# First stage of a two-layer transformer kernel on Trainium2: layer norm tile by tile, root on GpSimd, values in four PSUM banks

### What is the reference?

```python
x = L0_attn_x                                     # (8, 2048, 1024) float32
xn = _layernorm(x, axis=-1)                       # (x - mean) / sqrt(var + 1e-5)
# in _L0_attn_ref:
qkv = xn @ Wqkv.T + bqkv
q, k, v = jnp.split(qkv, 3, axis=-1)
# in _L0_ffn_ref:
scores = jnp.einsum('bld,d->bl', xn, w_router)
_, top_idx = jax.lax.top_k(scores, k)
...
x = x + _L0_attn_ref(xn, ...) + _L0_ffn_ref(xn, ...)
```

### What was edited?

- The tiles are taken one by one. For each, GpSimd raises the variance to the power -0.5 (`tensor_tensor` with `ALU.pow`), VectorE does the Newton step (four operations on 128x1) and forms minus mean times inverse root, and ScalarE writes the normalised tile by one `activation`. VectorE scores the tile before in between.
- GpSimd's queue asks for the value weights only once tiles 0 and 1 of x have landed; the projection, the bias and `wnat` are asked for between later roots. The relative table is asked for behind tile 5 and no longer ahead of x.
- TensorE multiplies the tile two places back (was four); values alternate between banks 2, 3 and 4, 5. The first `fold`, which writes banks 4 and 5, waits for the last value copy.
- A slot of x is free again once it is both scored and normalised.

```diff
--- before.py
+++ after.py
@@ -242,7 +242,7 @@
 
     dv = sem("dv_chain"); ac = sem("act_chain")
 
-    d_st = sem("d_stats"); a_rs = sem("a_rstd"); d_xn = sem("d_xn"); d_sc = sem("d_score"); p_tr = sem("p_tr"); a_xt = sem("a_xt")
+    d_st = sem("d_stats"); g_rs = sem("g_rstd0"); d_rs = sem("d_rstd0"); a_n0 = sem("a_xn0"); d_sc = sem("d_score"); p_tr = sem("p_tr"); a_xt = sem("a_xt")
     p_v = sem("p_v"); d_v = sem("d_v"); d_on = sem("d_ones"); d_scp = sem("d_scp"); d_rk = sem("d_rank"); d_ab = sem("d_ab")
     p_pb = sem("p_pb"); a_pb = sem("a_pb"); p_f = sem("p_fold"); a_f = sem("a_fold"); p_qk = sem("p_qk"); a_qk = sem("a_qk")
     a_rel = sem("a_rel")
@@ -265,14 +265,16 @@
     def sync_prog(e):
         for nm, hh in (("ident_bf", ident_bf), ("ident_f32", ident_f32), ("tri3", tri3)):
             e.dma_start(out=hh[:], in_=Hd[nm].ap()).then_inc(cst, 16)
-        e.dma_start(out=relf, in_=Hd["rel"].ap()).then_inc(rel_ld, 16)
         for t in range(NT):
             if t == 2:
                 e.dma_start(out=wr_b, in_=rep("w_router")).then_inc(wr_ld, 16)
+            if t == 6:
+                e.dma_start(out=relf, in_=Hd["rel"].ap()).then_inc(rel_ld, 16)
             if t == 4:
                 e.dma_start(out=bvb, in_=rep("bv")).then_inc(bt_ld, 16)
             if t >= 8:
                 e.wait_ge(d_sc, t - 7)
+                e.wait_ge(a_n0, t - 7)
             e.dma_start(out=xin[t % 8], in_=x_r[t]).then_inc(x_ld[t % 8], 16)
         e.dma_start(out=boutb, in_=rep("bout")).then_inc(bt_ld, 16)
         e.dma_start(out=bq1, in_=Hd["bqk1_col"].ap()).then_inc(b1_ld, 16)
@@ -344,13 +346,27 @@
 
 
     def gpsimd_prog(e):
+        e.memset(mh1, -0.5).then_inc(g_z, 1)
+        e.wait_ge(g_z, 1)
+        e.wait_ge(x_ld[1], 16)
         for j in range(4):
             e.dma_start(out=wv0[:, 2 * j:2 * j + 2, :], in_=wv_r[:, 2 * j:2 * j + 2, :]).then_inc(wv_ld, 16)
+
+        def rs(t):
+            e.wait_ge(d_st, t + 1)
+            e.tensor_tensor(rs0[:, t:t + 1], varE[:, t:t + 1], mh1, ALU.pow).then_inc(g_rs, 1)
+
+        for t in range(8):
+            rs(t)
         e.dma_start(out=projbd, in_=Hd["proj_bd"].ap()).then_inc(pj_ld, 16)
         e.dma_start(out=bqkb[:], in_=Hd["bqk_col"].ap()).then_inc(pj_ld, 16)
-        for f in range(16):
-            if f >= 4:
-                e.wait_ge(p_f, 2 * (f - 4) + 2)
+        for t in range(8, NT):
+            rs(t)
+            if t % 2 == 1:
+                f = (t - 9) // 2
+                e.dma_start(out=wnat[f], in_=wnat_r[f + 8]).then_inc(wn_ld[f], 16)
+        for f in range(4, 16):
+            e.wait_ge(p_f, 2 * (f - 4) + 2)
             e.dma_start(out=wnat[f % 4], in_=wnat_r[(f + 8) % 16]).then_inc(wn_ld[f % 4], 16)
         e.wait_ge(p_v, 32)
         e.dma_start(out=wblk, in_=wblk_r).then_inc(wb_ld, 16)
@@ -432,7 +448,6 @@
         e.wait_ge(p_qk, 64)
         for b in range(2):
             e.memset(kvbf[b], 0.0).then_inc(g_z, 1)
-        e.memset(mh1, -0.5).then_inc(g_z, 1)
         e.wait_ge(g_z, 3)
         e.wait_ge(d_ks, NT - 1)
         kscol(1)
@@ -458,7 +473,7 @@
 
     def tensor_prog(e):
         def tr0(t):
-            e.wait_ge(d_xn, t + 1)
+            e.wait_ge(a_n0, t + 1)
             if t >= 2:
                 e.wait_ge(a_xt, t - 1)
             for ci in range(8):
@@ -468,10 +483,10 @@
         def v0(t):
             e.wait_ge(a_xt, t + 1)
             for hf in range(2):
-                if t:
-                    e.wait_ge(d_v, 2 * (t - 1) + hf + 1)
+                if t >= 2:
+                    e.wait_ge(d_v, 2 * (t - 2) + hf + 1)
                 for ci in range(8):
-                    i = e.matmul(bank(2 + hf), xnT[:, ci, t * 128:(t + 1) * 128], wv0[:, ci, hf * 512:(hf + 1) * 512],
+                    i = e.matmul(bank(2 + 2 * (t % 2) + hf), xnT[:, ci, t * 128:(t + 1) * 128], wv0[:, ci, hf * 512:(hf + 1) * 512],
                                  start=(ci == 0), stop=(ci == 7))
                 i.then_inc(p_v, 1)
 
@@ -501,17 +516,18 @@
         e.wait_ge(cst, 48)
         for t in range(NT):
             tr0(t)
-            if t == 4:
+            if t == 2:
                 e.wait_ge(wv_ld, 64)
-            if t >= 4:
-                v0(t - 4)
-        for t in range(NT - 4, NT):
+            if t >= 2:
+                v0(t - 2)
+        for t in range(NT - 2, NT):
             v0(t)
         e.wait_ge(pj_ld, 32)
         e.wait_ge(a_xt, NT)
         for f in range(16):
             i = e.matmul(bank(0)[:, f:f + 1], projbd[:, f % 8, :], bqkb[:, (f + 8) % 16:(f + 8) % 16 + 1], start=True, stop=True)
         i.then_inc(p_pb, 1)
+        e.wait_ge(d_v, 32)
         fold(0)
         for f in range(16):
             if f == 0:
@@ -861,18 +877,20 @@
             dst = kpT if f < 8 else qpT
             e.activation(dst[:, f % 8, tb * 512:(tb + 1) * 512], bank(6 + j % 2), AF.Relu, bias=bqp[:, f:f + 1]).then_inc(a_qk, 1)
 
-        for g in range(5):
-            if g < 4:
-                e.wait_ge(d_st, g + 1)
-                a(e.activation(lnv[:, 4 * g:4 * g + 4], varE[:, 4 * g:4 * g + 4], AF.Ln))
-                prev()
-                e.activation(rs0[:, 4 * g:4 * g + 4], lnv[:, 4 * g:4 * g + 4], AF.Exp, scale=-0.5).then_inc(a_rs, 1)
-            if g == 0:
+        def n0(t):
+            e.wait_ge(d_rs, t + 1)
+            if t >= 2:
+                e.wait_ge(p_tr, t - 1)
+            e.activation(xst[t % 2], xin[t % 8], AF.Identity, bias=lnv[:, t:t + 1], scale=rstd[:, t:t + 1]).then_inc(a_n0, 1)
+
+        for t in range(NT + 1):
+            if t < NT:
+                n0(t)
+            if t >= 1:
+                xt_ev(t - 1)
+            if t == 8:
                 e.wait_ge(rel_ld, 16)
                 e.activation(relb, relf, AF.Exp).then_inc(a_rel, 1)
-            if g:
-                for j in range(4):
-                    xt_ev(4 * (g - 1) + j)
         e.wait_ge(p_pb, 1)
         e.copy(bqp, bank(0)[:, 0:16]).then_inc(a_pb, 1)
         e.wait_ge(a_pb, 1)
@@ -907,7 +925,7 @@
 
         def kvb(t):
             if t == 0:
-                e.wait_ge(g_z, 2)
+                e.wait_ge(g_z, 3)
             e.wait_ge(p_kv, t + 1)
             if t:
                 e.wait_ge(p_cx, 3 * t)
@@ -998,55 +1016,50 @@
 
         v65h = v65.rearrange("p t (h w) -> p t h w", w=VW)
         e.memset(v65h[:, :, :, 64:66], 1.0).then_inc(d_on, 1)
-        e.wait_ge(wr_ld, 16)
-        d(e.tensor_reduce(sumw, wr_b, AX.X, ALU.add))
 
         def v_ev(t):
             if t == 0:
                 e.wait_ge(bt_ld, 16)
             for hf in range(2):
                 e.wait_ge(p_v, 2 * t + hf + 1)
-                e.tensor_tensor(v65h[:, t, hf * 8:(hf + 1) * 8, 0:64], bank(2 + hf).rearrange("p (h w) -> p h w", w=64),
+                e.tensor_tensor(v65h[:, t, hf * 8:(hf + 1) * 8, 0:64], bank(2 + 2 * (t % 2) + hf).rearrange("p (h w) -> p h w", w=64),
                                 bvb[:, hf * 512:(hf + 1) * 512].rearrange("p (h w) -> p h w", w=64), ALU.add).then_inc(d_v, 1)
 
-        for g in range(5):
-            if g < 4:
-                for j in range(4):
-                    t = 4 * g + j
-                    e.wait_ge(x_ld[t % 8], 16 * (t // 8 + 1))
-                    if t >= 2:
-                        prev()
-                    b = bst[:, (t % 2) * 12:(t % 2) * 12 + 12]
-                    d(e.bn_stats(b[:, 0:6], xin[t % 8][:, 0:512]))
-                    d(e.bn_stats(b[:, 6:12], xin[t % 8][:, 512:1024]))
+        for t in range(NT + 2):
+            if t < NT:
+                e.wait_ge(x_ld[t % 8], 16 * (t // 8 + 1))
+                if t >= 2:
                     prev()
-                    d(e.bn_aggr(mv[:, 2 * t:2 * t + 2], b))
+                b = bst[:, (t % 2) * 12:(t % 2) * 12 + 12]
+                d(e.bn_stats(b[:, 0:6], xin[t % 8][:, 0:512]))
+                d(e.bn_stats(b[:, 6:12], xin[t % 8][:, 512:1024]))
                 prev()
-                mvg = mv[:, 8 * g:8 * g + 8].rearrange("p (t k) -> p t k", k=2)
-                e.tensor_scalar_add(varE[:, 4 * g:4 * g + 4], mvg[:, :, 1], 1e-5).then_inc(d_st, 1)
-            if g:
-                q = slice(4 * (g - 1), 4 * (g - 1) + 4)
-                e.wait_ge(a_rs, g)
-                d(e.tensor_mul(nt16[:, q], rs0[:, q], rs0[:, q]))
+                d(e.bn_aggr(mv[:, 2 * t:2 * t + 2], b))
                 prev()
-                d(e.tensor_mul(nt16[:, q], nt16[:, q], varE[:, q]))
+                e.tensor_scalar_add(varE[:, t:t + 1], mv[:, 2 * t + 1:2 * t + 2], 1e-5).then_inc(d_st, 1)
+            if 1 <= t <= NT:
+                u = t - 1
+                if u:
+                    e.wait_ge(d_sc, u)
+                else:
+                    e.wait_ge(wr_ld, 16)
+                e.scalar_tensor_tensor(junk1, xin[u % 8], 1.0, wr_b, ALU.mult, ALU.mult,
+                                       accum_out=sraw[:, u:u + 1]).then_inc(d_sc, 1)
+            if t < NT:
+                c = slice(t, t + 1)
+                e.wait_ge(g_rs, t + 1)
```

(26 more changed lines are left out.)

### What does the profiler show before the change?

How to read it: one execution, slowest core, us unless ns; L and a number is a source line. 1 busy time by engine, 2 the same in 40 slices (tenths; PEclk the granted TensorE clock), 3 DMA queues, 4 the chain that set the end, 5 groups by cost and what they waited for, 6 DMA issues and landing times.

```text
span 2243.2 us, 31802 instructions; the slowest of 8 cores (2215.9 to 2243.2 us)
## 1 busy us (share of the span) xinstructions
PE 2053.8 (92%) x10762; PEld 894.3 (40%) x10762; DVE 1124.2 (50%) x1949; ACT 818.2 (36%) x990; POOL 184.2 (8%) x230
## 2 busy tenths in 40 slices
PE   0479958988989999999998999999999999999999
PEld 0234425544423333333322444444444444444444
DVE  3555166655359877777777113123333333333333
ACT  1115424443158888888887110110110110110110
POOL 1000033432000000000000000000000000000000
PEclk9999979999999999999999999999999999999999
DMA  8202611242172012101131442242252252242203
GB/s 182 68 24 38 90 49 67 76 104 57 47 205 47 1 46 47 46 1 47 37 38 18 80 55 29 29 57 29 38 76 38 38 76 38 38 76 38 38 10 150
DMA packets 99354, 127.31 MB, mean 57 GB/s; under 512 B 22144, under 2 KB 71680, under 8 KB 99072
## 3 DMA queue, kind: packets, MB, share of 16 engines
q0 software_dynamic: 79888, 54.80, 19.0%
q1 hardware_dynamic: 19312, 70.48, 9.3%
HBM read 163.08 MB, written 16.98 MB: 80 GB/s over the span
## 4 chain that ended last, share of the span: by engine, by line
PE 72%; ACT 9%; DVE 8%; issue 5%; DMA 4%; POOL 1%; SPq 1%; DVEq 0%; ACTq 0%; POOLq 0%
PE ps L813 30%; PE ps L828 15%; ACT arena L986 9%; PE ps L747 5%; PE ps L497 5%; PE ps L736 3%; DMA arena<-x 3%; PE ps L722 3%; PE ps L474 3%; PE ps L648 3%; PE ps L610 2%; DVE arena L1280 2%; PE ps L598 1%; DMA arena<-x_d 1%; DVE arena L1309 1%
## 5 line engine op out<-in xcount | busy, mean ns | idle before, releaser
L813 PE MATMUL ps<-arena 128*128 128x512 bf16 x3072 | 679.4, 385 | 0.0
L986 ACT ACTIVATE arena<-ps 128x1024 bf16<-128x1024 f32 x512 | 510.7, 1025 | 78.6 <-PE ps L736 45.9
L813 PEld LDWEIGHTS ps<-arena 128*128 128x128 bf16 x3072 | 304.2, 99 | 373.9 <-issue 48.8
L896 ACT ACTIVATE arena<-ps 128x512 bf16<-128x512 f32 x192 | 114.6, 597 | 837.8 <-PE ps L813 837.7
L1309 DVE TENSOR_TENSOR arena<-arena 128x1024 bf16<-128x1024 bf16 x512 | 346.0, 688 | 107.6 <-ACT arena L986 105.5
L828 PE MATMUL ps<-arena 128*128 128x512 bf16 x1536 | 334.3, 380 | 0.0
L747 PE MATMUL ps<-arena 128*65 128x512 bf16 x1024 | 311.9, 391 | 23.6 <-DVE arena L1280 12.9
L1340 DVE TENSOR_TENSOR arena<-arena,ps 128x512 bf16<-128x512 bf16 x128 | 88.0, 688 | 297.1 <-PE ps L813 297.1
L1353 DVE TENSOR_TENSOR arena<-arena,ps 128x512 f32<-128x512 f32 x192 | 132.0, 688 | 198.8 <-PE ps L828 198.8
L828 PEld LDWEIGHTS ps<-arena 128*128 128x128 bf16 x1536 | 150.7, 98 | 182.6 <-issue 5.7
L736 PE MATMUL ps<-arena 64*128 64x512 bf16 x1024 | 200.2, 387 | 13.0 <-DVE arena L1272 9.0
(11 more groups left out here) (143 smaller groups left out, 1452.4 us busy)
## 6 DMA issues: line engine op xcount, KB each, us to landing
arena<-x SPq DMA_DIRECT2D x32, 512.0 KB, 4.6
arena<-erel_d SPq DMA_DIRECT2D x16, 992.0 KB, 10.0
x_d<-arena SPq DMA_DIRECT2D x16, 512.0 KB, 2.8
arena<-x_d SPq DMA_DIRECT2D x16, 512.0 KB, 16.2
arena<-cmb_d SPq DMA_DIRECT2D x16, 512.0 KB, 8.7
arena<-gate_w POOLq DMA_DIRECT2D x16, 512.0 KB, 12.3
arena<-up_w POOLq DMA_DIRECT2D x16, 512.0 KB, 14.6
arena<-down_w POOLq DMA_DIRECT2D x16, 512.0 KB, 16.2
```

The costliest lines, as they stand in the source:

```text
L813: m = e.matmul(bank(2 * (i % 3) + which), w[:, ci, (k % 2) * 128:(k % 2 + 1) * 128], xnT[:, ci, tb * 512:(tb + 1) * 512], start=(ci == 0), ...
L896: e.activation(sg[i % 4], bank(2 * (i % 3)), AF.Silu).then_inc(a_si, 1)
L986: e.activation(attn[s % 4], ps[:, (s % 2) * 1024:(s % 2) * 1024 + 1024], AF.Exp).then_inc(a_ex, 1)
```

### How long did it take before?

| | before |
|---|---|
| time, median of 3 runs | 2235.15 us (2231.62 to 2236.91) |
| the profiled execution, its own time | 2244.72 us |
| its span, slowest core (all cores 2215.9 to 2243.2) | 2243.2 us |
| busy: PE, DVE, ACT, POOL | 2053.8, 1124.2, 818.2, 184.2 us |

### What did the forecast say?

The first stage, where VectorE and TensorE take turns, was taken as the bound; paced by VectorE's sum per tile it would end near 124 us, not 160.5, so 2235 - 36 = 2199 us, range 2185 to 2214.

### Did it help?

Faster: a run takes 1.7% less time than it did.

The changed kernel takes 2197.17 us (median of 6 runs, 2194.62 to 2199.72) against 2235.15 us for the kernel before beside it: a ratio of 0.983, 95% interval 0.9816 to 0.9843, so about 38 us less. Where an execution fell into a slower state (2520.75 us in one of the six of the kernel before), it is left out of the medians and ratios here. The profiled execution ran on core 0 as the slowest, span 2193.5 us; the cores lie between 2184.5 and 2193.5 us.

The account below looks back on a forecast made before the run.

Parts of the forecast that it names:

- the stage's serial loop is the bound, and what the stage gains reaches the end: First stage: VectorE and TensorE take turns until 160.5 us; TensorE is dense behind, so 36 us less reaches the end nearly whole.
- four banks with a lag of two, and ScalarE's normalising, bring the overlap: First stage: these let copies, matmuls and statistics overlap; VectorE then sets the pace at about 5.9 us, perhaps 5.6.
- the stage opens late because four tiles need their statistics first: Stage start before: opens only when four tiles have statistics, the last of the first eight tiles landing at 44.6 us.
- value weights land at about 44 us, and VectorE's own sum of 5.7 us a tile sets the pace from there: First stage: weights share the DMA with x; first value copies end at 49 us, eleven more tiles at 5.7 bring 112.
- GpSimd's power costs 0.55 us and hides behind the score of 1.22 us: First stage, each tile: GpSimd's 0.55 us power runs hidden behind VectorE's 1.22 us score.
- small operations: VectorE's sum per tile: seven or eight, each 0.16 us busy plus 0.1 idle, so 2.0 us.
- The forecast of the end of the stage, 124 us: First stage: 112 us plus 12 for normalise, transpose and three value tiles of 3.47; ends near 124, against 160.5.
- The way to slower, TensorE at half clock in the whole stage: First stage: value matmuls 6.9 us, a tile 7.9, stage end 171, kernel about 2246 us; chance of slower 0.03.

### Why was the prediction right, and which of its reasons were not?

The forecast was 2199 us; measured were 2197.17 beside 2235.15, ratio 0.983. The main cause of the gain is the distance between TensorE's value matmul and VectorE's copy of the same tile. The kernel before had none: TensorE multiplied tile t-4 behind the transposes of tile t, and VectorE copied tile t-4 behind normalising tile t, so normalise (0.82 us), transposes (0.61), matmuls (3.47) and copy ran in series, 5.83 us a tile, while VectorE waited 41 us in all for values; the statistics came on top, 7.0 us a tile from tile 4 to tile 15, where the changed kernel takes 5.77 with the statistics. The change lets TensorE multiply tile t-2. With that lag alone, everything else as before, the kernel took 2205.62 us beside 2231.13: 25 us of gain, and VectorE's wait for values fell to 19.5 us. About half of it comes from the first value matmul, which no longer stands behind the transposes of tile 4 and starts 12 us earlier (54.5 against 66.7 us on the same core). With only the lag of four put back into the changed kernel it took 2282.43 us, 51 us more than before (2231.13) in spite of all its other parts. The lag is enough for most of the gain, and without it there is none.

- **Forecast: the stage's serial loop is the bound, and what the stage gains reaches the end.** Right. The stage ended at 125.0 us instead of 160.8 (means of the eight cores), 36 us as forecast, and in all ten kernels measured the time behind the stage stayed between 2069 and 2074 us, whether the stage ended at 113.9 or at 211.7.
- **Forecast: four banks with a lag of two, and ScalarE's normalising, bring the overlap.** Half right. Of the three parts named, the lag carries it. With two banks in the changed kernel the time was 2196.80 us and the stage 1.3 us longer. With VectorE normalising it was 2200.96 us, 4 us more.
- **Forecast: the stage opens late because four tiles need their statistics first.** The step that failed. In the kernel before, VectorE's queue had the statistics of eight tiles, not four, ahead of the first normalising (at 48.10 us, behind tile 7 of x, which landed at 44.6). And the grouping is no main cause: with the grouped order put back into the changed kernel the time was 2184.96 us, 12 us less by the medians and 10 us by the stage end. Before, the first value matmul was late (65 us) since it stood behind the transposes of tile 4, in the second group; with the lag of two it comes at 54 us even in groups.
- **Forecast: value weights land at about 44 us, and VectorE's own sum of 5.7 us a tile sets the pace from there.** Right in size: first value matmul at 42.95 us, then 5.77 us a tile. But that start was taken as given by the DMA. It is the change's own doing: with the weights asked for first the changed kernel took 2184.19 us, its first value matmul at 30.94 us. The late request costs about 10 us of what the change could have given.
- **Forecast: GpSimd's power costs 0.55 us and hides behind the score of 1.22 us.** Wrong in this step. It took 1.44 us, and VectorE waited 0.5 us a tile for it. In the changed kernel it started 0.2 us after the score (50.99 against 50.80 us) and ended 0.4 us after it. With the score moved away from it the power took 0.55 us and the kernel 2188.62 us. The Trainium skill, in "SBUF — State Buffer", section "Who interferes with whom", says that a VectorE instruction with two inputs in SBUF contends with a GpSimd instruction that reads SBUF. By that rule the power contends with the score and not with the copies; the trace agrees, 1.44 us beside the score, which has two such inputs, and 0.55 beside the copies, which have one.
- **Why the sum still came out.** The forecast had 5.7 us a tile without any wait for the power. Measured were 5.77 with a wait of 0.5 us; with the score moved away from the power it was 5.2. So VectorE's own sum had been put half a microsecond too high, and the missing wait made up for it: luck. The term that was too large is the small operations, forecast as seven or eight and 2.0 us a tile. They are six and took 1.45 us, gaps included: 1.03 us for the four of Newton's step and the bias, 0.42 us for the two behind the statistics. The forecast of the end of the stage, 124 us, met 124.6 by a start and a pace that were both read rightly, though the reasons behind them were partly wrong.
- **The way to slower, TensorE at half clock in the whole stage.** It did not come: the granted clock was 1.00 (2.4 GHz) from 42.5 to 100 us and 0.93 behind that; only single tiles were slow, as the first after TensorE's wait of 14 us for the weights, with 5.35 us for its sixteen matmuls where 3.47 are usual. With the lag of four in the changed kernel, where TensorE idles longer between tiles, the mean granted clock from 60 to 180 us was 0.70 and sixteen value matmuls took 5.57 us.

What stays open: how the gain beyond the lag's 25 us divides. Order and lag together, in the kernel before, gave 30 us (2200.71 beside 2230.50), so there the order by tiles added some 5 us (stage end 130.1 us against 135.7 with the lag alone), while in the changed kernel it costs 10. The change also took the wait for the router weights (20.6 us before VectorE's first statistics) from the head of VectorE's work and put its reduction at the end; this was not run by itself. It can be worth much beside the lag: VectorE's waits for router weights and x fell from 31.3 to 7.4 us by the whole change, and were 13.9 us with the value weights asked for first. Without the lag it brought nothing: with the lag of four put back these waits were short too (6.5 us), and the kernel was slower than before. The parts overlap, as some give (ScalarE's normalising) and some cost (late weights, power beside the score, order by tiles), so their prices need not add.

### What carries over to other kernels?

When engines pass tiles in a ring, count the steps between a tile's producer and its consumer in each in-order queue: if both stand in the same step, the stage runs in series however many buffers it has. Here two steps of distance were worth 25 us, two more banks little: the stage was 1.3 us longer without them. The changed kernel with the lag of four had the four banks and still ran in series. And a transfer that the first matmul needs should not be put behind others merely to let the first tile land earlier; compare how much later each then lands (4.4 against 12 us here).

### What did the runs show of the hardware?

- A GpSimd `tensor_tensor` power on 128x1 took 0.55 us alone or beside statistics and value copies, and 1.44 us when it started under a VectorE `scalar_tensor_tensor` on two SBUF tiles of 128x1024 (1.23 us). In a case where it started first, 0.26 us ahead of the score, it took 0.55 us. In the trace the contention looks like a slower instruction, not like a wait.
- With 5.8 us a tile, of which TensorE worked about 4.1, its granted clock stayed at 1.00 for nearly all of the stage; with 13.6 us a tile the mean fell to 0.70, part of the time at 1.2 GHz. There the serial stage was slowed twice: its matmuls took 5.57 us a tile and not 3.47.
